# Audio tower, attention stage: the rows of score maxima reach the stack in one transfer a half instead of three

### Which function is being tuned?

```python
q = q.reshape(b, n, 2 * H, DH).transpose(0, 2, 1, 3) * scale      # H = 8, DH = 16
k = k.reshape(b, n, 2 * H, DH).transpose(0, 2, 1, 3)
v = v.reshape(b, n, H, 2 * DH).transpose(0, 2, 1, 3)
dots = jnp.einsum('bhid,bhjd->bhij', q, k)
attn = jax.nn.softmax(dots, axis=-1)
attn = attn.reshape(b, H, 2, n, n)
attn = attn[:, :, 0] - lam * attn[:, :, 1]
out = jnp.einsum('bhij,bhjd->bhid', attn, v)
```

### What was edited?

The three transfers of a half, one for each part of the maxima, each 8 rows of 256 read and one row of `QS` written, become one of 24 rows read and three rows of `QS` written. The bytes and where they go are the same. The counts waited for follow, 16 for each transfer.

```diff
                 def max_rows(t, g):
                     sp.wait_ge(max_copied, t.n * 2 + (g + 1))
-                    for s in range(3):
-                        sp.dma_start(QS[t.p][STACK + s:STACK + s + 1, HALF * g:HALF * g + HALF, :],
-                                     MT[g][HALF * s:HALF * s + HALF, :, :].rearrange("h j t -> h (j t)")).then_inc(max_rows_in[g], 16)
+                    sp.dma_start(QS[t.p][STACK:STACK + MAXROWS, HALF * g:HALF * g + HALF, :], MT[g][:].rearrange("h j t -> h (j t)")).then_inc(max_rows_in[g], 16)
...
                     if s % HALF == 0:
-                        pe.wait_ge(max_rows_in[s // HALF], t.n * 48 + 48)
+                        pe.wait_ge(max_rows_in[s // HALF], t.n * 16 + 16)
...
                     act.wait_ge(max_turned, t.n * 2 + (g + 1))
-                    after(act, max_rows_in[g], t.n * 48)
+                    after(act, max_rows_in[g], t.n * 16)
                     nc.scalar.activation(MT[g][:].rearrange("h j t -> h (j t)"), bank_bf16(7)[0:3 * HALF, 0:NTP], ACT.Copy).then_inc(max_copied, 1)
```

### What did one profiled run look like?

How to read it: one execution, slowest core, us unless ns; L and a number is a source line. 1 busy time by engine, 2 the same in 40 slices (tenths; PEclk the granted TensorE clock), 3 DMA queues, 4 the chain that set the end, 5 groups by cost and what they waited for, 6 DMA issues and landing times. The chain is left out here.

```text
span 711.5 us, 15718 instructions
## 1 busy us (share of the span) xinstructions
PE 553.7 (78%) x5111; PEld 353.7 (50%) x5111; DVE 465.9 (65%) x966; ACT 453.9 (64%) x984; POOL 158.8 (22%) x160
## 2 busy tenths in 40 slices
PE   4506768998999999999999995458800876988996
PEld 2404334555555655555555553436600544756664
DVE  0697547875677767677776742774597677856354
ACT  1767745886778887777887774627622344664563
POOL 0403014453123333212323040300075011200000
PEclk9857979999999999999999998568955898999998
DMA  8000624343444434344343300100012321100000
GB/s 130 0 0 9 193 68 134 95 119 88 109 134 111 112 109 114 90 134 128 95 124 99 91 2 1 28 0 1 0 31 47 87 48 34 27 9 11 12 11 15
DMA packets 63606, 47.19 MB, mean 66 GB/s; under 512 B 29063, under 2 KB 57170, under 8 KB 63442
## 3 DMA queue, kind: packets, MB, share of 16 engines
q1 hardware_dynamic: 62314, 46.20, 25.6%
q10 hardware_dynamic: 1256, 0.53, 0.4%
HBM read 30.59 MB, written 15.72 MB: 65 GB/s over the span
## 5 line engine op out<-in xcount | busy, mean ns | idle before, releaser
L932 DVE TENSOR_REDUCE NM<-PS 128x2 f32<-128x510 f32 x256 | 169.1, 684 | 94.0 <-PE PS L709 92.3
L847 ACT ACTIVATE EX<-PS 128x512 f32<-128x512 f32 x256 | 148.2, 592 | 67.4 <-PE PS L718 65.0
L718 PE MATMUL PS<-QS,KS 99*128 99x256 bf16 x512 | 100.0, 278 | 15.8 <-DMA QS<-MT 14.8
L709 PE MATMUL PS<-KS,QS 96*128 96x255 bf16 x512 | 99.4, 276 | 3.0 <-DVE NM L932 2.9
L718 PEld LDWEIGHTS PS<-QS,KS 99*128 99x128 bf16 x512 | 38.3, 98 | 76.0 <-issue 45.2
L733 PE MATMUL PS<-EX,ones 128*32 128x256 f32 (+1 forms) x1024 | 69.5, 389 | 0.0
L733 PE MATMUL PS<-EX,V 128*32 128x256 f32 (+1 forms) x1024 | 69.3, 388 | 0.0
L557 POOL TENSOR_TENSOR QR<-QR,QP 128x512 f32<-128x512 f32 x28 | 32.5, 1160 | 109.9 <-ACT QR L807 109.6
L709 PEld LDWEIGHTS PS<-KS,QS 96*128 96x128 bf16 x512 | 47.8, 99 | 16.2 <-DVE NM L932 8.2
L1031 POOL TENSOR_TENSOR O<-AH 128x256 f32<-128x256 f32 x32 | 23.3, 729 | 142.4 <-DVE AH L953 142.3
L733 PEld LDWEIGHTS PS<-EX,V 128*32 128x32 f32 (+1 forms) x1024 | 27.4, 110 | 24.3 <-issue 13.1
(11 more groups left out here) (300 smaller groups left out, 1112.1 us busy)
## 6 DMA issues: line engine op xcount, KB each, us to landing
parts_scratch<-QP SPq DMA_DIRECT2D x32, 384.0 KB, 3.0
QS<-parts_scratch SPq DMA_DIRECT2D x32, 192.0 KB, 3.2
KS<-parts_scratch SPq DMA_DIRECT2D x32, 192.0 KB, 3.3
QS<-parts_scratch SPq DMA_DIRECT2D x32, 128.0 KB, 2.9
KS<-parts_scratch SPq DMA_DIRECT2D x32, 128.0 KB, 3.1
QS<-parts_scratch SPq DMA_DIRECT2D x32, 64.0 KB, 2.9
KS<-parts_scratch SPq DMA_DIRECT2D x32, 64.0 KB, 3.0
QS<-MT SPq DMA_DIRECT2D x96, 4.0 KB
```

Source lines behind the costliest of these rows:

```text
L709: mm = nc.tensor.matmul(PS[:, s % 2, NTP * j:NTP * j + NT], QS[t.p][0:STACK, s, TP * j:TP * j + TP], KS[t.p][0:STACK, s, 0:NT], start=True ...
L718: mm = nc.tensor.matmul(PS[:, 2 + s % 2, NTP * j:NTP * j + NTP], KS[t.p][:, ORDER[s], TP * j:TP * j + TP], QS[t.p][:, ORDER[s], :], start= ...
L847: nc.scalar.activation(EX[s // 4 % 2][:, s % 4].rearrange("p j t -> p (j t)"), PS[:, 2 + s % 2, :], ACT.Exp).then_inc(exps_ready, 1)
L932: nc.vector.tensor_reduce(NM[:, s, :], PS[:, s % 2, :].rearrange("p (j k) -> p j k", j=2)[:, :, 0:NT], AX.X, ALU.max, negate=True).then_in ...
```

### How long did it take before?

| | |
|---|---|
| Time, median of 3 runs | 712.02 us (711.03 to 716.91) |
| The profiled execution | 713.36 us, its span 711.5 us |
| PE busy | 553.7 us (78%) |
| DVE busy | 465.9 us (65%) |
| ACT busy | 453.9 us (64%) |
| Transfers QS<-MT | 96, 4.0 KB each |
| PE busy from 254 to 275 us | 20.33 of 21.00 us, granted clock 1.00 |

### Faster or slower?

The kernel now needs 1.6% less time.

With one transfer a half the kernel takes 702.09 us (median of 10 runs, 699.82 to 708.03), beside 713.74 us for the kernel before in the same session (median of 10, 710.42 to 718.9). The ratio is 0.9842, with a 95% interval of 0.9801 to 0.9883: 11.3 us faster, between 8.4 and 14.2. (The ratios here come with their intervals from the runs themselves and are not quotients of the two medians given beside them; those differ by up to 0.4%.) The profiled execution took 699.82 us, its span is 698.0 us, 13.5 us less than before.

What follows compares the result with a forecast made beforehand. TensorE was taken to bound the attention stage, waiting at each step for the last of three issues. Savings of 6.9, 1.38 and 1.38 us, 9.7 in all, took 712.0 to 702.3 us; predicted 702.5, 8 chances in 10 for 700 to 707.

Steps and rivals of the forecast that it cites:

- The forecast of the total: Whole kernel: 9.7 us less, 712.0 to 702.3 us, given as 702.5 us; faster by over 1%: 0.75.
- the clock: In the later stages, TensorE's clock could take back some of the gain; no size given.
- The steady term: Attention's steady steps: twelve TensorE waits for the first half's row maxima, 0.58 us each, go entirely, 6.9 us.
- The long wait: The longest TensorE wait for maxima between 130 and 420 us, 2.0 us, loses two issues, 1.38 us.
- another wait that might come in its place: A different wait could show once TensorE's wait for the maxima is gone and take some gain back; no size given.
- The first wait: The 5.97 us wait ahead of the first attention step loses two issues, 1.38 us.
- The way to the other side: Merged transfer on fewer DMA engines takes over 1.4 us longer, wait grows half a microsecond a step, about 719 us; slower: 0.03.

### Why was the prediction right, and where its terms were off?

**The main cause.** The gain comes from TensorE's wait for the first half's maxima at the start of each step. SyncE issued three transfers for them, 0.69 us apart, and the last let TensorE go on about 0.6 us after it was free. With one issue the rows land in time: the waits between 130 and 420 us fell from 13 and 8.9 us to 1 and 0.5 us, and the steady step fell from 21.05 to 20.38 us. With only the first half's three transfers merged the kernel took 703.39 us beside 711.24 and steps of 20.38 us; with only the second half's merged it took 714.42 us. With two useless transfers issued right behind the merged one, so that SyncE issued as many as before, the kernel took 704.09 us and steps were still 20.38 us. It is the place of the last issue ahead of the wait that counts, not the number of issues.

**The forecast of the total** was 9.7 us less, by the sum 702.3 us, and 702.5 us in the last line; measured were 11.3 us less (8.4 to 14.2) and 702.09 us. The direction and the cause held. That the size held too is in part luck: one term was too small, one too large, and the clock, which the sum left out, came on top in the two profiles.

**The steady term** was forecast as twelve waits of 0.58 us, 6.9 us in all. The nine steady steps alone gained 6.04 us, 0.67 each, so twelve of them would give 8.1 us, an estimate: a step gained a little more than the gap that TensorE's matmul row names, and the term was about 1.2 us too small.

**The long wait** of 1.96 us in the fourth step was forecast to lose two issues, 1.38 us. It did not show in any of the five kernels that issued fewer than three transfers for the first half's rows in the later steps. The forecast also named another wait that might come in its place: one for a stack's `KS` rows showed in an early step with only the first half merged (1.22 us), with the spare transfers (0.86 us) and with the very first half in three (0.65 us), and not in the changed kernel.

**The first wait** was forecast to lose two issues, 1.38 us. From SyncE's first issue to TensorE's start it fell from 3.39 to 2.45 us in the changed kernel, and was 2.46 to 2.67 us in three other kernels with one transfer there: 0.7 to 0.9 us gained. The step that failed is the assumption that one transfer of 24 rows is issued and lands as fast as a piece of 8. Its issue takes SyncE 0.80 us (median) where a piece takes 0.66, and its packets take 0.16 us longer; the two make 0.3 of the 0.44 us that are missing in the changed kernel, and the rest stays open. In the trace's packets, the pieces and the whole look like this (the median time from the first 512-byte packet's start to the last one's end, and the 4-byte packets that close the transfer):

```
8 rows  -> 1 row  of QS:   8 x 512 bytes, 0.10 us, then 8 x 4 bytes
16 rows -> 2 rows of QS:  16 x 512 bytes, 0.23 us, then 2 x 4 bytes
24 rows -> 3 rows of QS:  24 x 512 bytes, 0.26 us, then 3 x 4 bytes
```

The totals of the profile agree. Before:

```profile
DMA packets 63606, 47.19 MB, mean 66 GB/s; under 512 B 29063, under 2 KB 57170, under 8 KB 63442
```

and after:

```profile
DMA packets 62934, 47.19 MB, mean 68 GB/s; under 512 B 28391, under 2 KB 56498, under 8 KB 62770
```

Each count falls by 672, which is 32 halves times 21, and 21 is what is left of 3 x 8 small packets less 3. With the first half in two pieces the profile has 224 packets fewer, 16 halves times 14, which is 2 x 8 less 2. If each DMA engine that takes part closes its share with one small packet, the merged transfer ran on three engines, eight rows each, where a piece ran on eight with one row each. The Trainium skill, page "DMA: Bandwidth & Descriptors", section "Why a DMA increments its semaphore by 16 and not by 1", states the rule: a transfer is split over the largest number of engines, up to 16, that divides the outermost size other than 1 on both sides. By that rule 24 rows into 3 give three engines, and a piece, 8 rows into the 8 maps of one row of the stack, gives eight. The small packets of the trace, three and eight, agree with both.

**The way to the other side** was that the rows spread over fewer engines and the transfer takes over 1.4 us longer. The spreading came true and the price did not: 0.26 us in place of 0.10. At 4 KB a piece the packets are short beside the 0.66 us of an issue. The price did not fit its own sum either: 1.4 us longer would only have kept the old wait, since two issues less save 1.38 us, and half a microsecond more a step asks for 1.9 us.

**How close it was.** The forecast had the rows land 0.7 us before TensorE wants them. From the issue at 258.95 us and with the 2.45 us of the first wait, an estimate from two rows of the changed kernel, they land at 261.40 us, and TensorE starts at 261.59: 0.2 us to spare. Part of the 0.7 us went to the longer issue and packets, and the transfer was not held up by the queue: its first packet started 0.64 us after its issue ended, as that of the last piece in the kernel before (0.65 us). In the run with two pieces it was about nothing: issued from 240.88 us, with that kernel's own 2.75 us of the first wait, they land at 243.63, and TensorE started at 243.52 with no gap.

**The clock** was not in the forecast's sum. In these windows of the kernel before, the last number but two is the granted clock:

```profile
100.00:102.00 2.00, 2.00 (x12) 1.42 (x10) 0.12 (x2) 0.55 (x2) 0.00 (x0) 0.50 0.01 2
...
112.00:114.00 2.00, 0.91 (x7) 0.56 (x8) 2.00 (x5) 0.00 (x0) 1.62 (x2) 0.96 0.33 94
114.00:116.00 2.00, 2.00 (x19) 0.61 (x17) 1.23 (x2) 0.85 (x2) 0.00 (x0) 0.50 0.73 203
...
165.00:168.00 3.00, 3.00 (x20) 1.36 (x21) 1.32 (x2) 1.87 (x5) 0.00 (x0) 0.51 0.81 228
```

The waits ahead of its two falls, of the kernel before too:

```profile
113.09 0.39 PE L709 MATMUL PS<-KS,QS 96*128 96x255 bf16 x2 [2.05 <-DVE NM L932]
...
164.34 0.39 PE L718 MATMUL PS<-QS,KS 99*128 99x256 bf16 x2 [1.96 <-DMA QS<-MT]
```

After the 2.05 us in which TensorE waited for VectorE up to 113.09 us, and after the 1.96 us in which it waited for the maxima up to 164.34 us, TensorE ran at the lower level, 1.2 of 2.4 GHz. The changed kernel's profile shows neither fall, though it has the first of these waits as well, 2.19 us:

```profile
111.68 0.39 PE L707 MATMUL PS<-KS,QS 96*128 96x255 bf16 x2 [2.19 <-DVE NM L930]
```

and in the view of the windows:

```profile
100.00:102.00 2.00, 2.00 (x18) 1.70 (x16) 0.69 (x1) 1.21 (x3) 0.00 (x0) 0.87 0.02 6
...
112.00:114.00 2.00, 2.00 (x26) 1.05 (x26) 1.74 (x4) 0.85 (x2) 0.21 (x1) 1.00 0.76 203
```

The first step's 2.33 us have two parts. From the step's start, at its key projection, to the end of the wait for VectorE the kernel before took 13.47 us (99.62 to 113.09) and the changed one 12.71 (98.97 to 111.68): 0.76 us, with a clock that came back earlier, as the windows from 100 to 102 us show. The other 1.57 us lie behind that wait, where the clock fell in one kernel and not in the other. Neither part is shown to be the change's. With the very first half alone in one transfer the first step took 22.66 us and the clock fell; with the change and two spare transfers behind it, 22.67 us and it fell; with only the first halves merged, 20.44 us and it did not. The fall behind the wait of the fourth step is nearer to the change, which takes that wait away: none of the five kernels without the wait had it, and with only the second halves merged a wait of 1.77 us in that place was followed by the low clock again. Yet the kernel with only the very first half merged kept a wait of 1.70 us there, and its clock stayed at 1.00. In the two profiles the clock makes about the 2.33 us of the first step and, as an estimate, 1.3 us behind it (the kernel before took 66.02 us for the three steps behind the first, the one with only the very first half merged 64.70 us, with the same transfers there), which leaves 9.9 of the 13.5 us between the two spans. Over many runs the record points the same way: where the mean granted clock was 0.891 to 0.894, the kernel before took 709.96 to 710.68 us (five runs of another session), and where it was 0.892, the changed kernel took 699.82 to 701.11 us (four runs). About 10 us remain at the same mean clock, an estimate across two sessions. How much of the 11.3 us is the clock's is not shown more closely. The Trainium skill, page "TensorE: Matmul & The Clock Gate", section "Part 1: The HAM clock gate", says that the number of matmuls that one kernel runs at the low clock at its start differs from run to run. No run here counts them; the ten runs of the changed kernel agree in kind, with mean granted clocks from 0.874 (708.03 us) to 0.892 (699.82 us).

### What carries over to other kernels?

Where an engine waits for the last of several small transfers from one queue, each issue ahead of the wait costs its issue time (0.66 us here) while the bytes cost little (0.10 us for 4 KB); merge those, or issue the needed ones first and the others behind. It pays once for each wait and only up to the gap: here one issue fewer already took the whole 0.6 us, and the same merge for rows that are wanted eight heads later gave nothing. When merging, look at how the new shape spreads over the DMA engines, since by the small packets three rows written ran on three engines. A part of one profile's gain may be the clock's, so compare the same step in several kernels before it is put down to the change.

### What did the hardware show beyond the forecast?

- One transfer's issue time hangs on its shape: 0.66 us for 8 rows into one row of the stack, 0.80 us for 24 rows into three, and 0.35 us for 8 rows of 512 bytes into device memory (medians of 96, 32 and 64 issues).
- Eight packets of 512 bytes closed by eight small ones were done in 0.10 us, sixteen closed by two in 0.23 us and twenty-four closed by three in 0.26 us. Read as eight packets on each of two or three engines, at 27 ns each by their records (0.22 us, an estimate), it is the eight on one engine that set the time.
- A wait of TensorE of about 2 us was followed by the low clock in the kernel before (2.05 and 1.96 us) and with only the second halves merged (1.77 and 1.72 us), and by the full clock in others (2.19 us with the change, 1.70 us with only the very first half merged).
